# ScalarE copies the turned probabilities before the next exponential, and VectorE prepares the output stage's operands half by half

## The chip, the cores and the metric

The kernel runs on one core of a Trainium2 chip. Its engines are TensorE (PE: matrix products and transposes; PEld is its weight load), VectorE (DVE), ScalarE (ACT), GpSimd (POOL) and SyncE (SP), which here only issues transfers (DMAs). The engines run side by side, each through its own instructions in order, and wait for one another with semaphores. The metric is the device time of one execution in microseconds (us); lower is better.

## The reference

The program computes, on x of 64 batches x 32 positions x 512 features in float32, four residual steps: `x = x + layer(x)`. Layers 0 and 2 multiply each batch by the weight matrix of its own adapter. Layer 1 is a base projection plus a gated low-rank mixture of experts. Layer 3, the largest, is attention with a paged cache, and it is the one the change touches:

```python
q = _rope(_rmsnorm(x @ Wq), pos); k = _rope(_rmsnorm(x @ Wk), pos); v = x @ Wv
kc = k_cache[block_table]; vc = v_cache[block_table]         # 512 cached positions per batch
scores = einsum('bqhd,bkhd->bhqk', q, k_all) * SCALE         # 32 query heads on 8 key heads
scores = where(valid, scores, -1e30)
probs = softmax(scores, axis=-1)
o = einsum('bhqk,bkhd->bqhd', probs, v_all)
return einsum('bse,de->bsd', o, Wo)
```

## The kernel before

The program is a row of stages, each a block in which every engine has its own loop. The two that matter are `attention` and `output_layer`.

**Attention.** The work runs over 64 batches and, in each, 8 key heads; a batch and a head make a unit. A unit's tile is 128 rows (4 query heads x 32 positions) by 544 keys (512 cached, 32 own). TensorE's order in head h is: `score` of unit h+2 (L1163, four matmuls into `psS`), `weigh` of unit h (L1192, eight matmuls of cached values with `PT`), after every odd head `weigh_own` (L1203), then `turn` of unit h+1 (L1174, four transposes of `probs` into `psP`) and after every even head `turn_own` (L1181). VectorE masks the scores and finds their extreme (L1257, `at_scores` and `at_least`). ScalarE takes the exponential with `least` as its bias and sums it (`exp`, L1314, writes `probs`), and copies the turned probabilities out of `psP` (`keep_cached`, L1323, writes `PT`). In the first five heads of a batch ScalarE also copies one page of keys for the next batch (L1058, with a register loaded from the page table). `psP` is one buffer: a `turn` waits until the copy before it is done, and a `weigh` waits until the copy of its own unit is done. `scores`, `psS` and `PT` are double. In ScalarE's loop head h issues `exp` of unit h+2 first and `keep_cached` of unit h+1 behind it.

**Output.** Before it, a small stage turns `Wo` and splits it in a high part `WH` and a low part `WL` (float32r), so that three products make one of float32 precision. Then 16 tiles of 128 rows are worked, each in two halves of 16 heads. For a half SyncE loads `o` (the unnormalised attention output) and `inv` (one over the softmax's sums, broadcast); VectorE multiplies them (L1463, signals `scaled`); ScalarE casts the product to `OH` (L1455, signals `high`, and waits with `done` until TensorE has finished the same half of the tile before); VectorE subtracts to get the rest `OL` (L1468, waits for `high` and `done`, signals `low`); TensorE runs 48 matmuls of the half (L1498, waits for `low`, signals `done`). `add` (L1477) adds the row of x to a finished tile; in VectorE's loop it follows `low_parts` of the next tile. There is one buffer of `o`, `OH` and `OL` per half. SyncE's loop for tile t is: wait for `low` of (t, half), load (t+1, half), for both halves; then wait for `added` of tile t, store it, and load a row of x. So the loads of tile t+2 stand in SyncE's queue behind the store of tile t. The order on every engine is the order in which the code is written; no scheduler changes it.

Of the kernel before, what the change touches and what calls it, by code (L numbers as in the profile page):

```python
# [24 lines left out]
DH, HQ, HK = 128, 32, 8  # L25
# [945 lines left out]
def attention(nc, ident, table, lens, qT, k_resident, kT_own, v_cache, v_own, oT, inverse):  # L971
# [15 lines left out]
    with Scope(nc) as c:  # L987
# [43 lines left out]
        def known(b):  # L1031
            return isinstance(b, int)

        def batches(eng, body):

            for b in range(2):
                body(b, b)
            with eng.Fori(1, B // 2 - 2) as i:
                for s in range(2):
                    body(i * 2 + s, s)  # L1040
            for b in range(B - 4, B):
                body(b, b % 2)

        def exists(b, h):
            return not known(b) or 0 <= b * HK + h < UNITS

        def at(b, s, h):

            return b + h // HK, (s + h // HK) % 2, h % HK
# [5 lines left out]
        def gather(eng, move, b, s, n, sem):  # L1055

            page = eng.value_load(tab[0:1, ds(b * NPP + n, 1)], min_val=0, max_val=PAGES - 1)
            move(K[:, s, n + 1, :, :], k_resident[:, ds(page, 1), :, :]).then_inc(sem, 1)  # L1058

        def wait_slot(eng, b):  # L1060

            if not known(b) or b >= 2:
                eng.wait_ge(scored, b * HK - HK)
# [241 lines left out]
        @block.scalar  # L1305
        def _(act):
            def exp(b, s, h):
                unit = b * HK + h
                if h == 0 and (not known(b) or b >= 2):
                    act.wait_ge(sums_kept, b - 1)  # L1310
                if not known(b) or b >= 1:
                    act.wait_ge(own_turned, (b - 1) * PAIRS + h // 2 + 1)
                act.wait_ge(masked, unit + 1)
                nc.scalar.activation(probs[:, h * KEYS:(h + 1) * KEYS], scores[:, h % 2, :], ACT.Exp,  # L1314
                                     bias=least[:, h % 2:h % 2 + 1], scale=-1.0,
                                     accum_out=sums[:, s, h:h + 1]).then_inc(exped, 1)

            def keep_cached(b, h):
                unit = b * HK + h
                act.wait_ge(turned, unit + 1)  # L1320
                if not known(b) or unit >= 2:
                    act.wait_ge(weighted, unit - 1)
                nc.scalar.copy(PT[:, h % 2, :, :], psP[:]).then_inc(cached_kept, 1)  # L1323

            act.wait_ge(table_loaded, 32)
            for n in ACTS:
                gather(act, nc.scalar.copy, 0, 0, n, k_act)
            exp(0, 0, 0)
            keep_cached(0, 0)
            exp(0, 0, 1)  # L1330

            def body(b, s):
                for h in range(HK):
                    if exists(b, h + 2):
                        exp(*at(b, s, h + 2))
                    if exists(b, h + 1):
                        keep_cached(b + (h + 1) // HK, (h + 1) % HK)
                    if h < GATHER and exists(b + 1, 0):
                        if h == 0:
                            wait_slot(act, b + 1)  # L1340
                        gather(act, nc.scalar.copy, b + 1, 1 - s, ACTS[h], k_act)

            batches(nc.scalar, body)


def output_layer(nc, ident, Wo, oT, inverse, x_in, result):
# [3 lines left out]
    with Scope(nc) as c:  # L1350
        WH, WL = c.sb("ol_WH", [P, HQ, D], F32R), c.sb("ol_WL", [P, HQ, D], F32R)

        with Scope(nc) as w:
# [7 lines left out]
            @block.sync  # L1361
            def _(sp):
                for a in range(BLOCKS):
                    if a >= 2:
                        sp.wait_ge(turned, a - 1)
                    sp.dma_start(nat[:, a % 2, :, :], blocks[a]).then_inc(loaded[a % 2], 16)
# [30 lines left out]
        with Scope(nc) as w:  # L1397
# [60 lines left out]
            @block.vector  # L1458
            def _(dve):
                def low_parts(t):  # L1460
                    for half in range(2):
                        dve.wait_ge(loaded[half], t * 32 + 32)  # L1462
                        nc.vector.tensor_tensor(o[:, half, :, :, :], o[:, half, :, :, :], inv[:, half, :, :, :],  # L1463
                                                ALU.mult).then_inc(scaled, 1)
                    for half in range(2):
                        dve.wait_ge(high, t * 2 + (half + 1))  # L1466
                        dve.wait_ge(done, t * 2 + (half + 1))  # L1467
                        nc.vector.tensor_tensor(  # L1468
                            OL[:, half, :, :].rearrange("d h (j s) -> d j h s", j=BPT), o[:, half, :, :, :],
                            OH[:, half, :, :].bitcast(F32).rearrange("d h (j s) -> d j h s", j=BPT),  # L1470
                            ALU.subtract).then_inc(low, 1)

                def add(t, i, r):
                    dve.wait_ge(done, t * 2 + 4)
                    dve.wait_ge(x_loaded[r], i * 16 + 16)  # L1475
                    dve.wait_ge(stored[r], i * 16 + 16)
                    nc.vector.tensor_tensor(y_row[:, r, :], ps[:, r, :], x_row[:, r, :],  # L1477
                                            ALU.add).then_inc(added, 1)

                low_parts(0)  # L1480
                with nc.vector.Fori(0, TILES // 2 - 1) as i:
                    for r in range(2):
                        low_parts(i * 2 + (r + 1))
                        add(i * 2 + r, i, r)
                low_parts(TILES - 1)
                for r in range(2):
                    add(TILES - 2 + r, TILES // 2 - 1, r)
# [76 lines left out]
```

## Time and profile before

| | us |
|---|---|
| median of 3 timed runs | 3004.78 (3001.21 to 3010.51) |
| the profiled execution | 2993.32, its span 2991.6 |
| TensorE busy (matmul) | 2724.7 (91% of the span) |
| TensorE weight load busy | 2198.7 (73%) |
| VectorE busy | 1493.2 (50%) |
| ScalarE busy | 1454.2 (49%) |
| GpSimd busy | 786.1 (26%) |
| mean granted TensorE clock | 0.956 of full speed |
| exponentials of attention (L1314), 512 | 383.4, 749 ns each |
| copies of turned probabilities (L1323), 512 | 293.9, 574 ns each |

A row of instructions in order of time begins with its start and its duration in us; "x4" merges four neighbours of one kind; the bracket at its end gives how long the engine was idle before it and what released it. Matmuls overlap and their ends are modelled, so distances between starts say more than durations. Busy time is a share of a whole span: it says which engine works most, not which wait ends last at a given place. A row of the chain of work is start, duration and what ran. The ratio of the granted clock is against 2.4 GHz; its lower level is 1.2 GHz, half of that.

### The profile page before, as it was taken

What the parts mean: (1) busy time and instruction counts of PE and PEld (TensorE: products, weight loads), DVE (VectorE), ACT (ScalarE), POOL (GpSimd) and SP (SyncE); (2) the same over time, 40 slices, a digit from 0 to 9 for tenths busy, and PEclk for the clock granted to TensorE, in tenths of its full rate; (3) what the DMA queues carried; (4) which work ended last, traced back from release to release, by engine and by line L of the source; (5) the groups of instructions that cost most, each with busy time, mean ns of one, the idle gap of its engine ahead of it and who ended that gap; (6) DMA issues with size and microseconds to landing.
All of it is one profiled execution on the core that took longest, in us unless ns stands there. A gap on an engine that the chain in (4) does not pass through costs nothing. (4 is left out here: it accounts for less than half of the span.)

```text
span 2991.6 us, 58368 instructions
## 1 busy us (share of the span) xinstructions
PE 2724.7 (91%) x16400; PEld 2198.7 (73%) x16400; DVE 1493.2 (50%) x3170; ACT 1454.2 (49%) x3919; POOL 786.1 (26%) x1073
## 2 busy tenths in 40 slices
PE   5768587999999986999999999999999998599998
PEld 4334325888888875888888888888888887477777
DVE  3632376787877504444444444444444444434343
ACT  2730295666666424565656555555555554211111
POOL 0100013666666402232323232323232321000000
PEclk8988798999999998999999999999999999799999
DMA  6422432333332335454545454545454543655553
GB/s 225 130 60 84 143 99 81 96 106 95 105 96 92 113 136 190 155 178 153 178 153 178 153 179 153 179 153 179 153 179 153 179 153 118 217 190 190 189 189 133
DMA packets 271580, 439.84 MB, mean 147 GB/s; under 512 B 26237, under 2 KB 141693, under 8 KB 271494
## 3 DMA queue, kind: packets, MB, share of 16 engines
q1 hardware_dynamic: 234630, 304.61, 30.2%
q0 software_dynamic: 36864, 134.23, 13.5%
q8 instruction: 36, 0.59, 0.1%
q14 instruction: 50, 0.41, 0.0%
HBM read 337.84 MB, written 100.93 MB: 147 GB/s over the span
## 5 line engine op out<-in xcount | busy, mean ns | idle before, releaser
L1192 PEld LDWEIGHTS at_psO<-at_PT,at_V 128*128 128x128 f32 x4096 | 496.4, 191 | 178.3 <-ACT at_PT L1323 134.4
L1314 ACT ACTIVATE at_probs<-at_scores,at_least 128x544 f32<-128x544 f32 x512 | 383.4, 749 | 483.7 <-DVE at_least L1257 482.9
L1257 DVE CUSTOM_DVE_ANT_0 at_scores<-at_psS,at_mask 128x544 f32<-128x544 f32 x512 | 370.6, 724 | 447.5 <-PE at_psS L1163 444.2
L1192 PE MATMUL at_psO<-at_PT,at_V 128*128 128x128 f32 x4096 | 583.0, 285 | 9.0 <-DMA at_V<-in_L_cond_v_cache,at_rows_slot 4.6
L1163 PE MATMUL at_psS<-at_K,at_Q 128*128 128x256 f32 (+1 forms) x2048 | 555.6, 394 | 15.6 <-POOL at_K L1058 15.6
L960 POOL TENSOR_TENSOR pr_m<-pr_u,crossed 128x256 f32<-128x256 f32 x320 | 355.6, 1131 | 211.4 <-DVE pr_u L913 211.4
L1163 PEld LDWEIGHTS at_psS<-at_K,at_Q 128*128 128x128 f32 x2048 | 350.3, 191 | 42.6 <-issue 15.8
L1323 ACT COPY at_PT<-at_psP 128x512 f32<-128x512 f32 x512 | 293.9, 574 | 49.7 <-PE at_psP L1174 38.2
L812 PE MATMUL pr_ps<-pr_WH,XH 128*128 128x512 f32 x768 | 316.4, 412 | 0.0
L1174 PE MATMUL at_psP<-ident,at_probs 128*128 128x128 f32 x2048 | 307.8, 273 | 0.5 <-ACT at_probs L1314 0.5
L812 PE MATMUL pr_ps<-pr_WH,XL 128*128 128x512 f32 x768 | 303.4, 395 | 0.0
L812 PE MATMUL pr_ps<-pr_WL,XH 128*128 128x512 f32 x768 | 300.2, 391 | 0.0
L1125 POOL DMA_INDIRECT at_V<-in_L_cond_v_cache,at_rows_slot x256 | 241.8, 945 | 115.2 <-issue 62.4
L863 ACT ACTIVATE pr_junk<-pr_ps 128x128 f32<-128x128 f32 x640 | 168.6, 278 | 202.3 <-PE pr_ps L812 202.3
L1498 PE MATMUL ol_ps<-ol_WH,ol_OH 128*128 128x512 f32 x512 | 206.7, 404 | 46.9 <-DVE ol_OL L1468 46.9
L1174 PEld LDWEIGHTS at_psP<-ident,at_probs 128*128 128x128 f32 x2048 | 241.3, 141 | 1.0 <-ACT at_probs L1314 1.0
L1455 ACT CAST ol_OH<-ol_o 128x2048 fp32r<-128x2048 f32 x32 | 61.0, 1907 | 329.3 <-DVE ol_o L1463 262.0
L1121 POOL COPY at_rows_slot<-at_rows 128x4 int32 (+1 forms) x64 | 11.9, 187 | 792.9 <-PE at_psO L1192 792.9
L1498 PE MATMUL ol_ps<-ol_WL,ol_OH 128*128 128x512 f32 x512 | 205.0, 400 | 0.0
L1498 PE MATMUL ol_ps<-ol_WH,ol_OL 128*128 128x512 f32 x512 | 204.2, 399 | 0.0
L1058 DVE COPY at_K<-k_resident 128x256 f32 x320 | 107.9, 337 | 189.3 <-issue 148.5
L928 DVE TENSOR_TENSOR pr_y<-pr_m 128x512 f32<-128x512 f32 x160 | 159.1, 994 | 74.0 <-PE pr_psT L821 69.8
(157 smaller groups left out, 3834.1 us busy)
## 6 DMA issues: line engine op xcount, KB each, us to landing
qT<-pr_turned_out SPq DMA_DIRECT2D x128, 256.0 KB, 2.3
at_Q<-qT SPq DMA_DIRECT2D x64, 512.0 KB, 3.3
oT<-at_out SPq DMA_DIRECT2D x64, 512.0 KB, 6.4
ol_o<-oT SPq DMA_DIRECT2D x32, 1024.0 KB, 8.5
ol_inv<-inverse SPq DMA_DIRECT2D x32, 1024.0 KB, 10.3
l0w_nat<-in_L_cond_weight SPq DMA_DIRECT2D x16, 1024.0 KB, 5.5
at_K<-kT_own SPq DMA_DIRECT2D x128, 128.0 KB, 3.1
x<-l_y_row SPq DMA_DIRECT2D x48, 256.0 KB, 2.0
```

Of the source, the lines that this page charges most:

```text
L812: last = nc.tensor.matmul(ps[:, t % AHEAD, :], x[:, t, k, :], w[:, s, k, :], start=k == 0 and n == 0, stop=k == KC - 1 and n == 2)
L863: nc.scalar.activation(junk[:, g, :], ps[:, a, g * DH:(g + 1) * DH], ACT.Square, accum_out=sums[:, a, g:g + 1]).then_inc(squared, 1)
L928: nc.vector.tensor_tensor(y[:, r, :, :, :], m1[:, r, :, :, :], m2[:, r, :, :, :], ALU.add).then_inc(summed, 1)
L960: last = nc.gpsimd.tensor_tensor(m2[:, r, :, half, :], u[:, r, :, 1 - half, :], table, ALU.mult)
L1125: pool.indirect_dma_start(out=V[:, s, n, :], out_offset=None, in_=v_rows, in_offset=bass.IndirectOffsetOnAxis(ap=rows_slot[:, s, n:n + 1], ...
L1163: last = nc.tensor.matmul(part.rearrange("p (n k) -> p n k", k=PSIZE), Q[:, s, h, :], K[:, s, pages, h, :], start=True, stop=True)
L1174: last = nc.tensor.transpose(psP[:, n, :], probs[:, start + n * P:start + (n + 1) * P], ident[:])
L1192: last = nc.tensor.matmul(psO[:, q, h % QUAD, :], V[:, s, n, h * DH:(h + 1) * DH], PT[:, h % 2, n, :], start=h % QUAD == 0 and n == 0, sto ...
L1257: nc.vector.tensor_tensor_reduce(out=scores[:, h % 2, :], in0=psS[:, h % 2, FROM:FROM + KEYS], in1=mask[:, s, first:first + KEYS], scale=- ...
L1314: nc.scalar.activation(probs[:, h * KEYS:(h + 1) * KEYS], scores[:, h % 2, :], ACT.Exp, bias=least[:, h % 2:h % 2 + 1], scale=-1.0, accum_ ...
L1323: nc.scalar.copy(PT[:, h % 2, :, :], psP[:]).then_inc(cached_kept, 1)
L1498: last = nc.tensor.matmul(ps[:, r, :], x[:, half, h, :], wt[:, half * HALF + h, :], start=half == 0 and h == 0 and n == 0, stop=half == 1 ...
```

## The change

Two pieces of code change places with their neighbours; no instruction of work is added or dropped.

```diff
@@ attention, ScalarE's loop @@
                 for h in range(HK):
+                    if exists(b, h + 1):
+                        keep_cached(b + (h + 1) // HK, (h + 1) % HK)
                     if exists(b, h + 2):
                         exp(*at(b, s, h + 2))
-                    if exists(b, h + 1):
-                        keep_cached(b + (h + 1) // HK, (h + 1) % HK)
                     if h < GATHER and exists(b + 1, 0):
@@ output_layer, VectorE's low_parts @@
                         nc.vector.tensor_tensor(o[:, half, :, :, :], o[:, half, :, :, :], inv[:, half, :, :, :],
                                                 ALU.mult).then_inc(scaled, 1)
-                    for half in range(2):
                         dve.wait_ge(high, t * 2 + (half + 1))
                         dve.wait_ge(done, t * 2 + (half + 1))
```

On ScalarE, from the first unit of the attention stage on, the instructions before are (ISA and TENSOR_LOAD rows only set registers for the page copy `at_K`):

```order
L1314 ACTIVATE at_probs,at_sums<-at_scores,at_least 128x544
L1323 COPY at_PT<-at_psP 128x512
L1314 ACTIVATE at_probs,at_sums<-at_scores,at_least 128x544 x2
L1323 COPY at_PT<-at_psP 128x512
L1057 TENSOR_LOAD at_tab
L1057 ISA x2
L1058 ISA
L1058 COPY at_K<-k_resident 128x256
```

and after the change, at the same place:

```order
L1314 ACTIVATE at_probs,at_sums<-at_scores,at_least 128x544
L1323 COPY at_PT<-at_psP 128x512
L1314 ACTIVATE at_probs,at_sums<-at_scores,at_least 128x544
L1323 COPY at_PT<-at_psP 128x512
L1314 ACTIVATE at_probs,at_sums<-at_scores,at_least 128x544
L1057 TENSOR_LOAD at_tab
L1057 ISA x2
L1058 ISA
L1058 COPY at_K<-k_resident 128x256
```

The exponential of unit h+2 has moved from ahead of the copy of unit h+1 to behind it; the page copy stays last in its head.

On VectorE, in the output stage, the first tile and the loop's first turn before (L1463 the product, L1468 the low part, L1477 the addition of x):

```order
L1463 TENSOR_TENSOR ol_o<-ol_o,ol_inv 128x2048 x2
L1468 TENSOR_TENSOR ol_OL<-ol_o,ol_OH 128x4x16x32 x2
L1481 UNCONDITIONAL_BRANCH
L1481 ISA
L1463 TENSOR_TENSOR ol_o<-ol_o,ol_inv 128x2048 x2
L1466 ISA
L1468 TENSOR_TENSOR ol_OL<-ol_o,ol_OH 128x4x16x32
L1466 REGISTER_ALU
L1468 TENSOR_TENSOR ol_OL<-ol_o,ol_OH 128x4x16x32
L1474 ISA
L1475 ISA
L1477 TENSOR_TENSOR ol_y_row<-ol_ps,ol_x_row 128x512
```

and after it, the loop's first turn (the lines have moved up by one):

```order
L1463 TENSOR_TENSOR ol_o<-ol_o,ol_inv 128x2048
L1465 ISA
L1467 TENSOR_TENSOR ol_OL<-ol_o,ol_OH 128x4x16x32
L1463 TENSOR_TENSOR ol_o<-ol_o,ol_inv 128x2048
L1465 REGISTER_ALU
L1467 TENSOR_TENSOR ol_OL<-ol_o,ol_OH 128x4x16x32
L1473 ISA
L1474 ISA
L1476 TENSOR_TENSOR ol_y_row<-ol_ps,ol_x_row 128x512
```

The low part of half 0 now stands ahead of the product of half 1, and the product of half 1 behind it.

## Rows read from the trace of the kernel before

**Rows 1.** Stretches: length; busy us (count) PE, PEld, DVE, ACT, POOL; granted clock; DMA share, GB/s.
```profile
1147.00:2533.00 1386.00, 1369.98 (x9476) 1173.24 (x9476) 662.70 (x1857) 810.72 (x1852) 399.43 (x704) 1.00 0.48 162
2794.30:2800.00 5.70, 5.70 (x14) 4.44 (x15) 2.65 (x2) 0.00 (x0) 0.00 (x0) 0.50 0.29 91
2801.00:2840.00 39.00, 39.00 (x174) 32.28 (x173) 12.85 (x7) 5.73 (x3) 0.00 (x0) 1.00 0.63 227
```

**Rows 2.** TensorE in order of time, one batch of attention: start, duration, instruction.
```profile
1807.07 1.08 PE L1163 MATMUL at_psS<-at_K,at_Q 128*128 128x256 f32 x4
1808.05 1.16 PE L1192 MATMUL at_psO<-at_PT,at_V 128*128 128x128 f32 x8
...
1820.12 0.60 PE L1174 MATMUL at_psP<-ident,at_probs 128*128 128x128 f32 x4
1820.56 1.08 PE L1163 MATMUL at_psS<-at_K,at_Q 128*128 128x256 f32 x4
1821.48 1.08 PE L1192 MATMUL at_psO<-at_PT,at_V 128*128 128x128 f32 x8
1822.39 0.60 PE L1174 MATMUL at_psP<-ident,at_probs 128*128 128x128 f32 x4
1822.94 1.08 PE L1163 MATMUL at_psS<-at_K,at_Q 128*128 128x256 f32 x4
1824.06 1.16 PE L1192 MATMUL at_psO<-at_PT,at_V 128*128 128x128 f32 x8
```

**Rows 3.** ScalarE (one row of TensorE's weight load) in order of time, attention.
```profile
1155.29 0.75 ACT L1314 ACTIVATE at_probs<-at_scores,at_least 128x544 f32<-128x544 f32 x1 [7.74 <-DVE at_least L1257]
1156.19 0.42 PEld L1174 LDWEIGHTS at_psP<-ident,at_probs 128*128 128x128 f32 x4 [1.00 <-ACT at_probs L1314]
1156.88 0.59 ACT L1323 COPY at_PT<-at_psP 128x512 f32<-128x512 f32 x1 [0.75 <-PE at_psP L1174]
1157.36 0.75 ACT L1314 ACTIVATE at_probs<-at_scores,at_least 128x544 f32<-128x544 f32 x1
...
1820.76 0.59 ACT L1323 COPY at_PT<-at_psP 128x512 f32<-128x512 f32 x1
1822.69 0.75 ACT L1314 ACTIVATE at_probs<-at_scores,at_least 128x544 f32<-128x544 f32 x1 [1.35 <-DVE at_least L1257]
1823.44 0.56 ACT L1323 COPY at_PT<-at_psP 128x512 f32<-128x512 f32 x1
```

**Rows 4.** VectorE, ScalarE, TensorE in order of time, output stage; idle in brackets.
```profile
2589.45 2.29 DVE L1463 TENSOR_TENSOR ol_o<-ol_o,ol_inv 128x2048 f32<-128x2048 f32 x1 [8.80 <-DMA ol_inv<-inverse]
...
2807.92 2.29 DVE L1463 TENSOR_TENSOR ol_o<-ol_o,ol_inv 128x2048 f32<-128x2048 f32 x1 [10.97 <-DMA ol_inv<-inverse]
...
2819.16 1.91 ACT L1455 CAST ol_OH<-ol_o 128x2048 fp32r<-128x2048 f32 x1 [7.00 <-PE ol_ps L1498]
...
2821.10 2.29 DVE L1468 TENSOR_TENSOR ol_OL<-ol_o,ol_OH 128x2048 fp32r<-128x2048 f32 x1 [3.35 <-ACT ol_OH L1455]
2823.31 0.68 DVE L1477 TENSOR_TENSOR ol_y_row<-ol_ps,ol_x_row 128x512 f32<-128x512 f32 x1
2833.77 2.29 DVE L1463 TENSOR_TENSOR ol_o<-ol_o,ol_inv 128x2048 f32<-128x2048 f32 x1 [9.78 <-DMA ol_inv<-inverse]
2839.12 2.29 DVE L1463 TENSOR_TENSOR ol_o<-ol_o,ol_inv 128x2048 f32<-128x2048 f32 x1 [3.06 <-DMA ol_inv<-inverse]
2841.33 4.49 DVE L1468 TENSOR_TENSOR ol_OL<-ol_o,ol_OH 128x2048 fp32r<-128x2048 f32 x2
2843.67 0.50 PE L1498 MATMUL ol_ps<-ol_WH,ol_OH 128*128 128x512 f32 x1 [2.84 <-DVE ol_OL L1468]
```

**Rows 5.** The chain that ended last, output stage: start, duration, what ran.
```profile
2599.41 45.16 PE ol_ps L1498 x192
...
2794.21 46.63 PE ol_ps L1498 x192
...
2942.29 46.01 PE ol_ps L1498 x192
```

## The prediction

> **What bounds the kernel now.** I read four views: the table of stretches, the instructions in order of time (TensorE first, then the engines that release it), the chain of work that ended last, and the instruction order of both kernels. The change touches two stages. The attention stage, 1147 to 2533 us, keeps TensorE busy for 1369.98 of 1386 us at full granted clock [rows 1]. It looks like a stage with nothing to gain, but "busy" is a sum of overlapping matmuls, and a matmul that starts late hides under the modelled end of the one before it. So I read distances between starts. One head is: four score matmuls (for the head after next), eight weighing matmuls (this head), then four turning matmuls (next head). From score start to weigh start the clean distance is 1820.56 to 1821.48 = 0.92 us. In every second head it is longer: 1807.07 to 1808.05 = 0.98 (two more of the batch's eight heads read 0.98 and 1.00), and 1822.94 to 1824.06 = 1.12 [rows 2]. The weighing waits for ScalarE's copy of the turned probabilities (L1323): 1823.44 to 1824.06 is 0.62 from the copy's start to the weigh's start [rows 2, 3]. That copy starts 1820.76 − 1820.12 = 0.64 after the turn starts where ScalarE is free, but 1823.44 − 1822.39 = 1.05 where the exponential of 1822.69 (0.75 us) got in ahead of it [rows 2, 3]. So in four heads of eight the copy, which TensorE needs at once, sits behind an exponential it needs two steps later.
>
> In the output stage, from 2581 us on, the gaps are in the open: TensorE idles 2.84 us before tile 10, until VectorE's low part of half 0 [rows 4]; after such a gap the clock stands at 0.50 of full, its lower level of 1.2 GHz, for the stretch 2794.3 to 2800.0 [rows 1]. The chain shows pairs of tiles run without a gap in 45.16 to 46.63 us (192 matmuls) and a gap between pairs: 2599.41 to 2942.29 is 342.88 us for 14 tiles, 24.49 per tile [rows 5]. At full clock a tile needs 21.8: the last stretch of [rows 1] holds 172 matmuls in 39 us (its count has one cut at an end), 0.227 each, times 96. So 45.16 holds 1.6 us of slow start, and the worst pair's 46.63 holds 3.1.
>
> **The change, part 1: copy ahead of exponential.** Nothing is added or removed; 512 copies and 512 exponentials change places. After the change the copy starts 0.64 after its turn in every head. The weigh could then start 0.64 + 0.62 = 1.26 after the turn. TensorE gets there at the earliest after turning, own block and score: 1822.39 to 1822.94 is 0.55, plus 0.92 is 1.47; without the own block 0.44 + 0.92 = 1.36. Both exceed 1.26, so the wait is gone and nothing of the copy is left to see. Per batch of eight heads: 0.06 + 0.06 + 0.08 + 0.20 = 0.40 us. Times 64 batches: 25.6 us.
>
> What is late next is the exponential. It is ready before the copy (at 1822.69, 0.30 after its turn, is the latest kind), so it now starts when the copy lets it. The one place in the trace where an exponential follows a copy with its scores ready is 1156.88 to 1157.36, 0.48 us apart [rows 3]. So it starts 0.64 + 0.48 = 1.12 after the turn. From exponential to the turn that reads it the trace shows 1155.29 to 1156.19, 0.90 us, in an idle TensorE [rows 3]. The next turn can thus begin 2.02 after this one. The tightest spacing is 1820.12 to 1822.39 = 2.27, and its weight load starts about 0.11 ahead, at 2.16 [rows 2]. 0.14 us remain. The other heads have more. Cover gone means: an exponential x us later than this costs (x − 0.14) in up to four heads per batch, 256 times. Upper bound for x: if the copy had to end first, 0.59 instead of 0.48, x = 0.11, still hidden. A further wait between the two would go past the slack; that is rival D. Behind the exponential on ScalarE stand five copies of key pages per batch (L1058, 0.40 us). Copy 0.48, exponential 0.75 and page 0.40 are 1.63 of at least 2.27 us, and the pages are wanted only at the next batch's first score. VectorE's masked scores for head u wait for the exponential of head u−2, issued two heads earlier, so a delay of 0.8 us there does not reach them. SyncE's and GpSimd's queues wait for TensorE's counts and only follow it. Bounds of this part: 0 gained if another release stands just behind the copy's, 30 gained if the odd-numbered batches, which I did not list, lose somewhat more than 0.40. I take 25.6.
>
> Weighed against a page: the row shows the exponential starting 0.48 after a copy of 0.59 [rows 3], an overlap of 0.11. The Trainium skill (Advanced Engine Details and Errata, The Read-Write Bubble) says that on ScalarE and VectorE the memory's latency shows as a bubble between instructions, not pipelined from one to the next. By that rule the exponential would come after the copy's end plus a bubble, and the slack would be used up. The row disagrees for this pair, so the sum goes by the row.
>
> **Part 2: VectorE half by half in the output stage.** Before, per tile: multiply half 0, multiply half 1, subtract 0, subtract 1, add. Subtract 0 (what TensorE waits for) stands behind multiply 1, which waits for the second load: 2833.77 for the first multiply, 2839.12 for the second, 2841.33 for the subtraction, 2843.67 for TensorE [rows 4]. Now subtract 0 comes right after ScalarE's cast. From the first multiply to its cast: 2.29 and a hand-over of 0.04 = 2.33 (the cast's own, below, is 0.03); cast to subtraction 2819.16 to 2821.10 = 1.94; subtraction to TensorE 2841.33 to 2843.67 = 2.34. Together 6.61 instead of 9.90, so TensorE's release comes 3.29 earlier after a given load.
>
> But the loads are not given. SyncE issues tile t+2's loads only after storing tile t, so after VectorE's add of tile t, and the add now stands behind a longer serial row. Multiply 1 starts after subtract 0, then its own cast and subtraction follow, none of them overlapping. One turn of this loop: add's end to next first multiply, the load, 10.4 (it is 9.78 and 10.97 in the two rows [rows 4]; I take the middle); 2.33; 1.94; subtraction to next multiply 2.21 (as 2839.12 to 2841.33); 2.33; 1.94; subtraction to add 2821.10 to 2823.31 = 2.21; add 0.68. Sum 24.04 us per tile. The second load lands 5.35 after the first multiply starts (2833.77 to 2839.12), before multiply 1 is reached at 6.48, so it is hidden. TensorE's 21.8 plus a slow start of 1.6 is less than 24.04: the loop through VectorE and the loads sets the pace, with 0.6 to 2.3 us of idle TensorE before every tile instead of 3 before every second one. So most of what the reordering gives is given back, and the gain is mainly a one-time one at the start.
>
> From the start: first multiply at 2589.45 [rows 4], TensorE at 2596.1 rather than 2599.41. Tile 0 to 2619.3 (23.3, the slow clock lies in it), add 0 ends 5.0 later (cast 0.15, 1.94, 2.21, 0.68) at 2624.3. Tile 2's first multiply 2634.7, its TensorE start 2641.3, add 1 ends 2648.5. Tile 3 starts 2648.5 + 10.4 + 6.6 = 2665.5. Twelve turns of 24.04 later tile 15 starts at 2954.0; its own 21.8 and half a usual slow start, 0.8, more is 2976.6. Before, the last pair ends at 2942.29 + 46.01 = 2988.3 [rows 5]. Gain 11.7 us. With loads of 9.78 the turn is 23.4 and the gain 19.8; with 10.97 it is 24.6 and the gain 4.3.
>
> **Sum.** 25.6 + 11.7 = 37.3 us. The profiled execution took 2993.3 us (span 2991.6), so 2956.0 by its measure. The median of the timed runs is 3004.8, 11.5 above the profiled one; the same subtraction gives 2967.5 us.
>
> **Rivals.**
> *A, attention gives little.* The copy's release goes, but another wait ends within a few hundredths after it. For: 1.47 and 1.36 are only 0.1 to 0.2 above 1.26. Against: the clean head shows 0.92 with the copy timed just so. Price: between 0 and 13 us from attention, total about 2986 us.
> *B, the clock eats the output stage.* Every tile now starts after a gap. If each paid the worst slow start, 3.1, a tile would take 24.9 instead of 24.04: twelve times 0.86 is 10.3 more, and the stage would gain 1.4 instead of 11.7, 2978 us. Against: a tile that runs longer leaves no gap in front of the next, so it limits itself. The Trainium skill (TensorE: Matmul & The Clock Gate, HAM oscillation) describes just this, a burst loop that goes idle between bursts and starts each one at the half clock.
> *C, output gaps vanish.* If loads land 2.3 us sooner after the add than now, TensorE runs through: 16 tiles of 21.8 and one slow start of 1.6 from 2596.1 end at 2946.5, 41.8 gained there, total 2937 us. The two load rows speak against it.
> *D, slower: the exponential comes late.* Place: the turn after each odd head. If copy and exponential do not overlap and the second pays about 0.4 us more start, the turn waits 0.4 + 0.11 − 0.14 = 0.37, 256 times: 95 lost, less 25.6 and 11.7 gained, total about 3062. It decides (slower than before) from 0.29 us of extra delay on: 37.3 / 256 = 0.15 plus the slack 0.14. Only the row at 1157.36 excludes it, one instance at the stage's start.
> *E, nothing moves.* The order listings show both moves, so this has no share of its own.
>
> **Chances.** Forecast 0.70, A 0.12, B 0.07, C 0.05, D 0.06. Own range of the forecast: 2955 to 2981 (output 4 to 20, attention 20 to 30, and some 4 us between medians). The range for 8 in 10 takes in B and most of A: 2950 to 2992. About 0.3%, 9 us, is what a measurement can tell from no change. Faster 0.91, same 0.04 (the tail of A), slower 0.05.
>
> **What would show it.** In the changed profile: score to weigh 0.92 to 0.93 us in all heads but the batch's first (1.00, whose copy was not blocked before); a batch cadence near 20.98 instead of 21.38; copies 0.64 after their turn, exponentials 0.48 after the copy, and no turn that waits for ScalarE. In the output stage: tiles about 24.0 us apart, TensorE idle before nearly every tile, always for the low part of half 0, the first tile 3.3 us earlier. Wrong if turns wait for the exponential (D), if the cadence stays near 21.4 (A), or if the tiles come at 22 or 25 us (C, B).

## The result

| | before | after |
|---|---|---|
| median of the timed runs, us | 3004.89 | 2934.31 |
| range of 4 runs, us | 3001.21 to 3010.51 | 2930.21 to 2938.08 |
| profiled execution, us | 2993.32 | 2935.77 |
| ratio | | 0.9763 (95% interval 0.9743 to 0.9784) |

The change makes the kernel 70.6 us faster by the medians, 57.6 us by the two profiled executions. The forecast was 37.3 us faster, 2967.5 us, with a range from 2950 to 2992. The direction was right, the size was too small by almost half, and the measured time lies 16 us below the range.

The page of the profile after: its span, and TensorE's busy time with its share and count of matmuls, then the same for the weight loads and the other engines.

```profile
span 2934.0 us, 58368 instructions
PE 2673.6 (91%) x16400; PEld 2218.7 (76%) x16400; DVE 1494.0 (51%) x3170; ACT 1416.6 (48%) x3919; POOL 785.6 (27%) x1073
```

TensorE is still 91% busy. As before, this number does not say where 57 us went.

**Where it went.** The program up to the attention stage is the same in both kernels, yet the first weighing started at 1162.4 us in the profile before and at 1170.9 after. Over the runs of this study this moment lies between 1162.4 and 1170.9 whatever the kernel, so I count from it. All weighing weight loads of the kernel after, with first and last start, and how long these loads (and twice a matmul) stood idle until ScalarE's copy was done (total us, times), first after, then before:

```profile
L1192 PEld LDWEIGHTS at_psO<-at_PT,at_V x4096: 186/192/338, 1170.9 to 2484.5; 128*128 128x128 f32 x196
...
  ACT at_PT L1323: 32.1, 132
```

```profile
  ACT at_PT L1323: 135.6, 386
```

From 1170.9 to 2484.5 are 1313.6 us; before, the same two points lay at 1162.4 and 2530.5, 1368.1 us. Attention gave 54.5 us. The waits for the copy fell by 103 us, far more than that: a weight load that idles while the matmuls before it still run need not delay them. The output stage, from its first multiplication to its last add, went from 2589.45 to 2988.32 (398.9 us, the first in [rows 4]) to 2543.21 to 2930.74 (387.5): 11.3 us. The stage between is 0.2 shorter, and the 8.5 us by which attention began later are lost again: 54.5 + 11.3 + 0.2 − 8.5 = 57.5. The remaining 13 us between this and the medians lie in which executions were profiled: the one before took 11.6 us less than its kernel's median, the one after 1.5 us more.

**Attention after.** TensorE and ScalarE in order of time, one odd head, to be held against [rows 2, 3]:

```profile
1805.47 0.60 PE L1174 MATMUL at_psP<-ident,at_probs 128*128 128x128 f32 x4
...
1806.01 1.08 PE L1163 MATMUL at_psS<-at_K,at_Q 128*128 128x256 f32 x4
1806.10 0.59 ACT L1323 COPY at_PT<-at_psP 128x512 f32<-128x512 f32 x1 [0.94 <-PE at_psP L1174]
1806.59 0.75 ACT L1314 ACTIVATE at_probs<-at_scores,at_least 128x544 f32<-128x544 f32 x1
1806.93 1.05 PE L1192 MATMUL at_psO<-at_PT,at_V 128*128 128x128 f32 x8
1807.82 0.61 PE L1203 MATMUL at_psO<-at_PT_own,at_V_own 128*128 128x128 f32 x4
1808.27 0.60 PE L1174 MATMUL at_psP<-ident,at_probs 128*128 128x128 f32 x4
```

The copy starts at 1806.10, 0.63 after its turn at 1805.47, and the exponential 0.49 behind it. Score to weigh is 1806.01 to 1806.93 = 0.92 us, as forecast. The next step differs too: weigh to own block is 1806.93 to 1807.82 = 0.89 us. Before, in the same place, it was 0.99. The batch cadence, from the score starts of two batches 58 apart, first of the kernel before, then of the kernel after:

```profile
1205.42 1.08 PE L1163 MATMUL at_psS<-at_K,at_Q 128*128 128x256 f32 x4
...
2446.00 1.08 PE L1163 MATMUL at_psS<-at_K,at_Q 128*128 128x256 f32 x4
```

```profile
1213.49 1.08 PE L1163 MATMUL at_psS<-at_K,at_Q 128*128 128x256 f32 x4
...
2403.92 1.08 PE L1163 MATMUL at_psS<-at_K,at_Q 128*128 128x256 f32 x4
```

(2446.00 − 1205.42) / 58 = 21.39 us, and (2403.92 − 1213.49) / 58 = 20.52 us. That is a little over 0.86 per batch, about 55 over 64. I had forecast 20.98.

**Output stage after.** VectorE around tile 11, with TensorE's first matmul of that tile, against [rows 4]:

```profile
2794.89 0.69 DVE L1476 TENSOR_TENSOR ol_y_row<-ol_ps,ol_x_row 128x512 f32<-128x512 f32 x1
2806.45 2.29 DVE L1463 TENSOR_TENSOR ol_o<-ol_o,ol_inv 128x2048 f32<-128x2048 f32 x1 [10.88 <-DMA ol_inv<-inverse]
2810.72 2.29 DVE L1467 TENSOR_TENSOR ol_OL<-ol_o,ol_OH 128x2048 fp32r<-128x2048 f32 x1 [1.98 <-ACT ol_OH L1455]
2812.93 2.28 DVE L1463 TENSOR_TENSOR ol_o<-ol_o,ol_inv 128x2048 f32<-128x2048 f32 x1
2813.06 0.50 PE L1497 MATMUL ol_ps<-ol_WH,ol_OH 128*128 128x512 f32 x1 [2.45 <-DVE ol_OL L1467]
2817.19 2.29 DVE L1467 TENSOR_TENSOR ol_OL<-ol_o,ol_OH 128x2048 fp32r<-128x2048 f32 x1 [1.98 <-ACT ol_OH L1455]
2819.39 0.69 DVE L1476 TENSOR_TENSOR ol_y_row<-ol_ps,ol_x_row 128x512 f32<-128x512 f32 x1
2829.48 2.29 DVE L1463 TENSOR_TENSOR ol_o<-ol_o,ol_inv 128x2048 f32<-128x2048 f32 x1 [9.40 <-DMA ol_inv<-inverse]
```

The low part of half 0 (2810.72) follows 4.27 after the first multiplication (2806.45) and TensorE starts 6.61 after it, as worked out. Add to add is 2794.89 to 2819.39 = 24.50 here; from tile 3 (2621.11) to tile 15 (2908.61) TensorE's starts lie 23.96 us apart, forecast 24.04. From an add's end to the next load's arrival it is 10.9 us in this turn and 9.4 in the next. TensorE was idle 2.45 us before this tile. Over the stage from 2548 us on (total us, times, longest):

```profile
DVE ol_o L1463 <- DMA ol_inv<-inverse: 148.1, 15, 10.9
...
PE ol_ps L1497 <- DVE ol_OL L1467: 45.3, 15, 19.8
```

TensorE waited in 15 places, before the first tile (19.8) and before each from tile 2 on, for the low part of half 0. This is the forecast picture: gaps before nearly every tile in place of larger ones before every second.

### The profile page after: what moved, and what is told of

Read it like the earlier page. It is cut to its first block and busy times, and to the rows that moved or that the text cites. A ratio compares the mean times of both kernels' runs of the same rounds, so it can differ in the third digit from the quotient of the medians.

```text
span 2934.0 us, 58368 instructions
## 1 busy us (share of the span) xinstructions
PE 2673.6 (91%) x16400; PEld 2218.7 (76%) x16400; DVE 1494.0 (51%) x3170; ACT 1416.6 (48%) x3919; POOL 785.6 (27%) x1073
## 5 line engine op out<-in xcount | busy, mean ns | idle before, releaser
L1192 PEld LDWEIGHTS at_psO<-at_PT,at_V 128*128 128x128 f32 x4096 | 517.0, 191 | 102.1 <-issue 38.7
L1323 ACT COPY at_PT<-at_psP 128x512 f32<-128x512 f32 x512 | 300.1, 586 | 545.1 <-PE at_psP L1174 545.1
L1192 PE MATMUL at_psO<-at_PT,at_V 128*128 128x128 f32 x4096 | 556.0, 279 | 5.4 <-DMA at_V<-in_L_cond_v_cache,at_rows_slot 4.2
```

Of the source, the lines that this page charges most:

```text
L1192: last = nc.tensor.matmul(psO[:, q, h % QUAD, :], V[:, s, n, h * DH:(h + 1) * DH], PT[:, h % 2, n, :], start=h % QUAD == 0 and n == 0, sto ...
```

## The experiments

Each kernel was timed beside the kernel before on the same chip. Times are medians; a ratio is against the kernel before.

### ScalarE's order alone

The kernel before with the first hunk of the change only.

> Only ScalarE's order is changed; the output stage is as before. Theory (a late copy costs its gap and also the first weight load of the weighing, which then cannot run ahead under the score matmuls: 0.40 to 0.43 us of gaps plus 4 x 0.104 per batch): 0.84 x 64 = 54 us gained, about 2951 us, batch cadence 20.52. Rival (attention gave only the gaps that I counted, 26 us, and the rest of the 71 us came from elsewhere): about 2979 us.

Measured: 2941.8 us, ratio 0.9804 (0.9775 to 0.9832), 59 us with an uncertainty of 9. All weighing weight loads, first and last start:

```profile
L1192 PEld LDWEIGHTS at_psO<-at_PT,at_V x4096: 185/192/338, 1162.9 to 2476.7; 128*128 128x128 f32 x196
```

1313.8 us from first to last start, like the changed kernel's 1313.6, and a cadence of 20.525. The 54 us of the theory lie within the uncertainty; the rival, 2979 us, is outside. The surplus over my forecast sits in this half.

### VectorE's order alone

The kernel before with the second hunk only.

> Only VectorE's order in the output stage is changed. Theory: the loop through the add, the store and the next loads sets the pace, 24.0 us per tile, so 11 us gained, about 2993.5 us, and the attention's cadence stays at 21.39. Rival (the output stage hides more of the gain): 25 us or more, 2980 us or less.

Measured: 2988.19 us, ratio 0.9963 (0.9947 to 0.9979), 11 us with an uncertainty of 5. Attention's cadence is 21.385, unchanged. The rival's 25 us is excluded. In the profile the output stage takes 387.3 us, as in the changed kernel. The two ratios multiply to 0.9768, against 0.9763 for both together: within the intervals the halves add up.

### The new order in even heads only, and in odd heads only

```diff
-                    if exists(b, h + 2):
-                        exp(*at(b, s, h + 2))
-                    if exists(b, h + 1):
-                        keep_cached(...)
+                    if h % 2 == 0:        # the other kernel: h % 2 == 1
+                        keep_cached(...)  # then exp(...), each under its condition
+                    else:
+                        exp(...)          # then keep_cached(...)
```

> ScalarE's order is changed in heads 0, 2, 4, 6 only (where the exponential is ready after the turn began and gets in front of the copy); heads 1, 3, 5, 7 and the output stage as before. Theory: all of the attention's gain is here, about 54 us, 2951 us. Rival (where ScalarE's exponential runs beside the weighing matters, by contention, so that both kinds of head give a share): about half, 2978 us.

> ScalarE's order is changed in heads 1, 3, 5, 7 only, the output stage as before. Theory: the copies that come late stand in the even heads, so the cadence stays near 21.39 less at most 0.05 us per batch where head 1 makes its copy late in some batches: 0 to 3 us gained. Rival (any head in which the exponential stands behind the copy gives a share): 20 us or more.

Measured: even heads 2950.11 us, ratio 0.9834 (0.9805 to 0.9862), cadence 20.665; odd heads 2999.53 us, ratio 0.9997 (0.9985 to 1.001), cadence 21.385. So 0.72 of the 0.86 us per batch is in the even heads, and nothing is in the odd ones alone. The rival (a share for every head) fails. My theory was a little off too: by the cadence the even heads alone give 46 us, not 54 (the times, 50 us with an uncertainty of 9, do not tell these apart). The missing 0.14 per batch is one place. TensorE and ScalarE there, in the kernel with even heads only:

```profile
1811.02 0.60 PE L1174 MATMUL at_psP<-ident,at_probs 128*128 128x128 f32 x4
1811.07 0.75 ACT L1314 ACTIVATE at_probs<-at_scores,at_least 128x544 f32<-128x544 f32 x1 [0.60 <-DVE at_least L1257]
1811.45 1.08 PE L1163 MATMUL at_psS<-at_K,at_Q 128*128 128x256 f32 x4
1811.82 0.56 ACT L1323 COPY at_PT<-at_psP 128x512 f32<-128x512 f32 x1
1812.44 1.16 PE L1192 MATMUL at_psO<-at_PT,at_V 128*128 128x128 f32 x8
1813.43 0.60 PE L1174 MATMUL at_psP<-ident,at_probs 128*128 128x128 f32 x4
```

In head 1 the old order is still in force. TensorE is now quicker, and the exponential at 1811.07 becomes ready just after the turn at 1811.02 has begun; so it gets in front of the copy (1811.82), and the weigh comes 0.99 after its score and takes 0.99 to the next block. In the kernel before, this exponential had started 0.04 us ahead of its turn (1809.45 and 1809.49) and the copy came 0.71 us after the turn. The order in odd heads is worth nothing until the even heads are quick, and 9 us after.

### The new order in head 6 only

```diff
+                    if h == 6:
+                        keep_cached(...)  # then exp(...)
+                    else:
+                        exp(...)          # then keep_cached(...)
```

> ScalarE's order is changed in head 6 only, in front of the weighing that started 1.12 instead of 0.92 us after its score. Dose and response: by the distance between first starts 0.20 x 64 = 13 us, about 2992 us; by the theory of the weight load that is no longer hidden (0.20 + 0.104) x 64 = 19.5 us, about 2985.5 us, with head 7's weighing to own block at 0.89 instead of 0.995 us and the other heads unchanged.

Measured: 2977.01 us, ratio 0.9923 (0.9892 to 0.9954), 23 us with an uncertainty of 9; that interval alone does not tell 13 from 19.5. The cadence does: 21.075 against 21.388, 0.313 per batch or 20.0 us. The distance between first starts had given 0.20. TensorE in that kernel, first around the head with the new order in front of it, then around one with the old:

```profile
1817.07 1.08 PE L1163 MATMUL at_psS<-at_K,at_Q 128*128 128x256 f32 x4
1817.99 1.05 PE L1192 MATMUL at_psO<-at_PT,at_V 128*128 128x128 f32 x8
1818.88 0.61 PE L1203 MATMUL at_psO<-at_PT_own,at_V_own 128*128 128x128 f32 x4
...
1822.28 1.08 PE L1163 MATMUL at_psS<-at_K,at_Q 128*128 128x256 f32 x4
1823.21 1.16 PE L1192 MATMUL at_psO<-at_PT,at_V 128*128 128x128 f32 x8
1824.20 0.61 PE L1203 MATMUL at_psO<-at_PT_own,at_V_own 128*128 128x128 f32 x4
```

Two heads of one kernel stand side by side. Score to weigh is 0.92 in the first and 0.93 in the second: by the measure that I used, the second is clean. But weigh to own block is 0.89 and 0.99. Here a late copy costs 0.10 us though the weigh's first start is only 0.01 late.

### A spare copy between copy and exponential

ScalarE's new order, output stage as before, with `nc.scalar.copy(spare[:], keyf[:, 0:256])` between copy and exponential in heads 1, 3, 5, 7.

> The changed order of ScalarE in attention, with a copy of 128x256 (some 0.40 us, about 0.31 to the start of what follows) into a spare tile between copy and exponential in heads 1, 3, 5, 7; output stage as before. It measures how much slack the exponential has. Theory (slack 0.14 us in heads 1 and 5, 0.21 in 3 and 7, by my prediction): the turns now wait 0.17 + 0.10 + 0.17 + 0.10 = 0.54 us per batch, cadence 21.07, 35 us slower than with ScalarE's order alone. Rival (a wait of TensorE also costs its first weight load, 0.10 each): 0.4 more per batch, cadence 21.5. Rival (more slack than I counted): cadence stays at 20.5.

Measured: 2964.1 us (two runs), ratio 0.9878 (0.9838 to 0.9917), cadence 20.819, where ScalarE's order alone has 20.525. The cost is 0.294 per batch: not 0.54, not 0.94, and not nothing. ScalarE and TensorE (PEld is the weight load) in order of time:

```profile
1806.39 0.59 ACT L1324 COPY at_PT<-at_psP 128x512 f32<-128x512 f32 x1 [1.19 <-PE at_psP L1175]
1806.87 0.41 ACT L1338 COPY at_spare<-at_keyf 128x256 f32<-128x256 f32 x1
1807.17 0.75 ACT L1315 ACTIVATE at_probs<-at_scores,at_least 128x544 f32<-128x544 f32 x1
...
1808.07 0.42 PEld L1175 LDWEIGHTS at_psP<-ident,at_probs 128*128 128x128 f32 x4
1808.08 0.64 PE L1175 MATMUL at_psP<-ident,at_probs 128*128 128x128 f32 x4
1808.56 0.27 PE L1182 MATMUL at_psX<-ident,at_probs 128*128 128x128 f32 x1
```

The exponential starts at 1807.17, 0.30 later than it would behind the copy, and 0.91 before the turn at 1808.08. The turn's weight load (1808.07) starts 0.90 after its exponential, as in [rows 3] where TensorE stood idle for it, and only 0.01 ahead of the turn where 0.11 is usual: it was waited for. Turn to own block is 0.48 instead of 0.44. Over the batch, measured from block start to block start, the delay costs 0.04 us in two heads and 0.105 in two others. So the slack is 0.306 − 0.04 = 0.26 and 0.306 − 0.105 = 0.20 us, where I had 0.21 and 0.14. I had reckoned the weight load's usual start as the deadline, but it may come 0.05 late with no loss. The rival forecast of a slower kernel (D) was further off than I thought: the exponential can come 0.20 us later before it costs anything.

### The output stage's loads ahead of the store

Theory and rival of the output stage differed in what sets its pace: the loop through add, store and loads, or the rate of the loads. Two kernels cut the loop. In SyncE's queue the loads of tile t+2 now stand ahead of the store of tile t:

```diff
+                def next_loads(t):
+                    for half in range(2):
+                        sp.wait_ge(low, t * 2 + (half + 1))
+                        load(t + 1, half)
+                next_loads(0)
                 with nc.sync.Fori(0, TILES // 2 - 1) as i:
                     for r in range(2):
                         t = i * 2 + r
-                        for half in range(2):
-                            sp.wait_ge(low, t * 2 + (half + 1))
-                            load(t + 1, half)
+                        next_loads(t + 1)
                         store(t, r)
                         load_x(t + 2, r)
-                for half in range(2):
-                    sp.wait_ge(low, TILES * 2 - 3 + half)
-                    load(TILES - 1, half)
```

On the changed kernel:

> The changed kernel, and in the output stage SyncE issues the loads of tile t+2 before the store of tile t instead of behind it. Theory (the pace of 24 us per tile is the loop add, store, load): the loop is cut, the tiles run without a gap at TensorE's 21.76 us, the stage from its first multiply takes 6.6 + 348.2 + 2 to 3 = 358 instead of 387.5 us, about 30 us less than the changed kernel, 2904 us. Rival (the transfers' own rate sets the pace): the cadence stays near 24 us and the time near 2934 us.

On the kernel before:

> The kernel before with only SyncE's order changed as in the run before; ScalarE's and VectorE's order as before. Theory: once the loads are early, VectorE's order does not matter for the pace; 9.96 + 348.2 + 2 = 360 instead of 398.9 us, 39 us gained, about 2965 us. Rival (VectorE's old order keeps half 0 waiting for half 1): gaps of about 3 us remain before every second tile and the gain is under 15 us.

Measured: on the changed kernel 2900.02 us, ratio 0.9662 (0.9638 to 0.9686); on the kernel before 2961.14 us, ratio 0.9869 (0.9843 to 0.9895). The chain of work that ended last holds one unbroken piece of TensorE in each, first the changed kernel's, then the other's:

```profile
2545.80 350.60 PE ol_ps L1498 x1536
```

```profile
2604.29 350.92 PE ol_ps L1499 x1536
```

All 16 tiles take 350.6 and 350.9 us. At 21.76 us a tile, the distance between adds in the second kernel, that is 348.2 and one slow start of some 2.4. From first multiplication to last add the stage takes 357.2 us (387.5 with the store first) and 361.0 (398.9). The rival is refuted: the same bytes now hide behind the matmuls. They also land sooner: by the pages of the profile a load of `o` takes 6.5 us from issue to landing in the changed kernel and 5.1 with the loads early, one of `inv` 8.9 and 7.3 (medians). The waits of the changed kernel with early loads (total us, times, longest):

```profile
ACT ol_OH L1456 <- PE ol_ps L1498: 269.4, 30, 9.3
...
PE ol_ps L1498 <- DVE ol_OL L1468: 19.5, 1, 19.5
...
DVE ol_o L1464 <- DMA ol_inv<-inverse: 2.6, 1, 2.6
```

VectorE waits for a load once (2.6 us), TensorE only before the first tile, and ScalarE's cast for TensorE 30 times. Once the loop is cut, VectorE's order decides nothing but the start: 350.6 and 350.9 us of TensorE are nearly equal, and the new order begins 6.6 instead of 10.1 us after the first multiplication. The kernel with all three orders is the fastest of the study.

## Why the prediction was wrong

**Attention, the mechanism.** Right where I had seen a gap: score to weigh is 0.92 there in nearly every batch, the exponentials start 0.48 to 0.49 behind the copies, and no turn waits for ScalarE. The new order in the even heads carried the gain. It was not right in two details. The copies start 0.63 to 0.64 after their turn in most heads, but 0.71 in head 0 (1808.27 to 1808.98) and in some batches in head 2. And "nothing of the copy is left to see" holds only for the odd heads, as shown below.

**Attention, the term of 0.40 us per batch.** This is the step that failed. I priced a late copy by how much later the first matmul of the weighing starts after its score. The term should have been 0.87: averaged over 58 batches, 0.44 of such gaps (I had listed one batch, 0.40), and 0.43 us between that first matmul and the block behind it, 0.10 in each of four heads and 0.02 in head 2. The rows of the kernel before and after show what is in that piece. First weight load and first matmul of a late weighing, and the own block behind the eight:

```profile
1824.05 0.19 PEld L1192 LDWEIGHTS at_psO<-at_PT,at_V 128*128 128x128 f32 x1 [0.49 <-ACT at_PT L1323]
1824.06 0.38 PE L1192 MATMUL at_psO<-at_PT,at_V 128*128 128x128 f32 x1
...
1825.05 0.61 PE L1203 MATMUL at_psO<-at_PT_own,at_V_own 128*128 128x128 f32 x4
```

the loads of a weighing whose copy was only just in time, also before the change (its matmuls are those of 1821.48 in [rows 2]):

```profile
1821.39 0.97 PEld L1192 LDWEIGHTS at_psO<-at_PT,at_V 128*128 128x128 f32 x8 [0.21 <-ACT at_PT L1323]
```

and the first loads and the first matmul of a weighing in time, after:

```profile
1806.74 0.38 PEld L1192 LDWEIGHTS at_psO<-at_PT,at_V 128*128 128x128 f32 x2
1806.93 0.27 PE L1192 MATMUL at_psO<-at_PT,at_V 128*128 128x128 f32 x1
```

The late first matmul is given 0.38 us, the one in time 0.27. When a weighing waits for its copy, its first weight load waits too. In the late head it starts 0.01 us ahead of the matmul, and the next block comes 0.99 after the weigh; with 0.09 ahead it is 0.91; with 0.19 ahead, where the load runs under the last score matmul, it is 0.89. The less of the load fits in front of the first matmul, the later the rest of the block. The number was in my rows: [rows 2] show the eight matmuls of the late head as 1.16 us and of the clean one as 1.08. The experiment on head 6 gives the price of one place as 0.313 per batch, 0.20 of gap and 0.10 of load; the four places have gaps of their own and 0.10 of load each.

The same rows show what the change left. In the changed kernel the loads of the even heads still start only 0.03 to 0.08 ahead (averages by head), and weigh to next block is 0.91 to 0.97 there, 0.89 in the odd heads. In heads 2 and 6 the profile names the copy as what these loads waited for, and that is still 0.08 us per batch (an estimate from these distances) that I had called gone. In heads 0 and 4, another 0.15, it names nothing, before as after, and the cause stays open.

That the 0.10 us is the exposed load is read from these rows; no run changes the load alone. What the runs show is that the 0.10 comes and goes with the copy's lateness, head by head, and that where ScalarE's exponential runs beside the matmuls has no share that can be seen (odd heads only: ratio 0.9997).

**Attention, what is late next.** Right that the exponential has slack; the slack was 0.20 to 0.26 us instead of 0.14 to 0.21.

**Output stage.** Every duration on VectorE and ScalarE stood within 0.03 us, the load averaged 10.4 us as taken (9.4 to 10.9 from turn to turn), and the cadence came out at 23.96 for 24.04. The gain, 11.3 for 11.7, is so close partly by luck. Tile 3 began 1.9 us later than worked out, most of it by a longer slow start of tile 0; twelve turns took 1.0 us less and the last tile, with no slow start, 0.5 less. And with VectorE's old order the same stage took from 397.9 to 403.1 us in the six profiles that have it with the store first, with the new one 387.5 and 387.3, so a gain of 10 to 16 us is what the profiles show. One reading was wrong: the row of 39 us in [rows 1] counts 174 matmuls, not 172, which would give 21.5 us a tile; the 21.8 that I took was nevertheless near the 21.76 measured above. Rival C (no gaps) did not happen by itself, though cutting the loop brought just that. Rival B's slow clock did not happen in the changed kernel. In the stretch from tile 3 to the end the granted clock was full (length, busy times, then 1.00 ahead of the DMA share):

```profile
2621.00:2930.00 309.00, 286.12 (x1246) 233.00 (x1247) 121.31 (x64) 47.78 (x25) 0.00 (x0) 1.00 0.52 184
```

**The rule on bubbles.** The Read-Write Bubble of the Trainium skill (Advanced Engine Details and Errata) would have put the exponential behind the copy's end. The rows of the changed kernel have it at 1806.59 behind a copy of 1806.10 that takes 0.59, an overlap of 0.10, and so in every head. The measurement decides.

**The sum and the range.** 25.6 should have been about 55, 11.7 was about right: 66 to 67 us, which from the median before gives 2938 us, within the noise of the 2934 measured. My bound of "30 gained at most" for attention came from the same measure as the term, so the range had the same hole. A bound that rests on the term's own assumption is no bound.

## What to carry to other kernels

Price a wait of TensorE from the start of the block before it to the start of the block behind it, not to its own first matmul: here a waiting block also paid 0.10 us for its first weight load, even where the gap itself read 0.01. When a queue runs two jobs in turn, put first the one whose result is wanted soonest, and check how much later the other may come. And look for loops that pass through a transfer's queue: a store that stood ahead of the next loads cost the changed kernel some 30 us (ratios 0.9763 and 0.9662), almost three times what VectorE's order won.

## What the runs showed of the hardware

The granted clock after short gaps was not what I expected. In the kernel before, gaps of 2.84 us and more were each followed by a stretch at 0.50 of full, 1.2 GHz [rows 1, 4]. After the change 14 gaps of 0.7 to 2.45 us, one before each tile from tile 2 on, left it at 1.00. But in the kernel with VectorE's order alone, this matmul came after a gap of 2.39 us:

```profile
2811.03 0.50 PE L1497 MATMUL ol_ps<-ol_WH,ol_OH 128*128 128x512 f32 x1 [2.39 <-DVE ol_OL L1467]
```

and the clock of the four microseconds from there was 0.62 on average, while the stretch from 2642 to 2760 of the same kernel, with gaps of 1.5 to 2.1 us, had 1.00:

```profile
2811.00:2815.00 4.00, 3.97 (x11) 3.15 (x12) 2.18 (x1) 1.79 (x1) 0.00 (x0) 0.62 0.00 0
2642.00:2760.00 118.00, 110.30 (x480) 89.70 (x480) 46.11 (x24) 18.30 (x10) 0.00 (x0) 1.00 0.56 199
```

So gaps of nearly one length fell on both sides, and the length of a gap alone did not decide. Rival B was thus not far away: in this kernel three of eleven gaps (2.39, 2.42 and 3.33 us) were followed by the lower clock. The Trainium skill (TensorE: Matmul & The Clock Gate, HAM oscillation) describes bursts that each start slow after an idle wait; the kernel before shows it at its seven gaps of 2.84 to 4.39 us; the kernel after, with twice as many but shorter waits, does not.
